# Graph attention and expert layer on one core: two biases carried elsewhere, and a new order of the opening steps

## The diff under test

The value bias is no longer added into `vx`. As the rows of the softmax sum to one, it is added to the message instead: GpSimd multiplies it once by the value command (`bv_cv`), and ScalarE's `message_out` adds it, in an Identity activation with a bias where a Copy was. The query bias, which had a matmul, a copy and a VectorE addition for each part of `qkx`, is added to the small product that makes the key bias. The eight GpSimd additions of `add_bias` and the three VectorE additions of the query bias are gone. The opening steps stand in another order, on TensorE, on ScalarE and on GpSimd, and `first_locals` now waits for a score product.

```diff
@@ GpSimd
+            pool.wait_ge(cmd_ready, CV_OUT)
+            pool.tensor_tensor(bv_cv..., cv..., bias("bv").broadcast_to([128, T_ITER * B]), ALU.mult)
...
-            def add_bias(g):
-                pool.wait_ge(vx_even, g + 1)
-                pool.wait_ge(vx_odd, g + 1)
-                bs = slice(g * GB, (g + 1) * GB)
-                pool.tensor_tensor(vx[:, bs, :], vx[:, bs, :], R("bv").unsqueeze(1).broadcast_to([128, GB, D]), ALU.add)
...
+            def beside_scores(s):
+                if s > 0:
+                    pool.wait_ge(inv_done, s)
+                pool.wait_ge(t_done, s + 1)
+
+            first_context(0)
+            first_locals(0)
             first_context(1)
+            first_locals(1)
             pool.wait_ge(S("spread_ready"), 3 + TYPES)
             place(0)
-            first_locals(1)
-            add_bias(1)
-            pool.wait_ge(v_done, 1)
             key_columns(0, 2)
-            first_products(2)
+            first_context(2)
             place(1)
-            add_bias(2)
             pool.wait_ge(v_done, 2)
             key_columns(0, 3)
-            first_products(3)
+            first_context(3)
+            beside_scores(0)
+            first_locals(2)
             place(2)
...
@@ GpSimd, step
-                if opens(s) and opens(s + 5):
-                    first_products(s + 5)
                 if ahead(t, g, 4):
                     place(s + 4)
-                if opens(s) and opens(s + 5):
-                    add_bias(s + 5)
+                if opens(s) and opens(s + 6):
+                    first_context(s + 6)
+                if opens(s):
+                    pool.wait_ge(v_evac, 2 * (s + 5))
                 if not closing(t):
                     pool.wait_ge(t_done, s + 4)
+                if opens(s) and opens(s + 5):
+                    first_locals(s + 5)
+                if not closing(t):
                     masked_context(s, t, g)
@@ TensorE
-            pe.matmul(PC0[:, 0:TYPES], C("ones"), bq_w1[:, :], start=True, stop=True).then_inc(setup_mm, 1)
...
             x_values(5)
+            v_product(1, 1)
             x_values(6)
-            v_product(1, 1)
             x_values(7)
             local(4)
-            local(5)
-            local(6)
             penalties(0, 0)
             score_products(0)
             turn_parts(1)
-            local(7)
+            local(5)
             pe.wait_ge(in_rest, 32)
             v_product(2, 2)
+            local(6)
             pe.wait_ge(red_done, 1)
             penalties(1, 1)
             score_products(1)
+            local(7)
+            turn_parts(2)
             pe.wait_ge(pl_done, G)
             cond_x(0, U)
-            turn_parts(2)
+            v_product(3, 3)
             cond_x(1, ST[:, 2, :])
-            v_product(3, 3)
@@ VectorE
-            dve.tensor_scalar(bk_w2[:, :], ck_w2..., bias("k"), None, ALU.mult)
+            dve.scalar_tensor_tensor(bk_w2..., ck_w2[:, :, :], bias("k"),
+                                     bq_w1[:, :].unsqueeze(1).broadcast_to(...), ALU.mult, ALU.add)
...
-                dve.tensor_copy(qbias[:, :], PC0[:, 0:TYPES]).then_inc(qbias_ready, 1)
...
-                dve.tensor_tensor(qkx[:, bs, :, 0:TYPES], qkx[:, bs, :, 0:TYPES],
-                                  qbias...broadcast_to([128, (gb - ga) * GB, T_ITER, TYPES]), ALU.add)
...
-            dve.wait_ge(S("vx_ready"), 1)
@@ ScalarE
-                    op = act.activation(msg_s..., M[:, b, :], ACT.Copy, scale=scale)
+                    op = act.activation(msg_s..., M[:, b, :], ACT.Identity, scale=scale, bias=added)
...
             local_out(4)
+            parts_turned(1)
             local_out(5)
+            exps(0)
             local_out(6)
-            parts_turned(1)
             local_out(7)
-            exps(0)
             parts_turned(2)
```

More of the change, by code:

```diff
@@ L45 @@
 BIAS = {n: i for i, n in enumerate(("qin", "pl", "pc", "q", "k", "mu", "cb", "pk", "pv", "qt0", "qt1", "qt2",
-                                    "qt3", "init", "iq", "ik", "ln1g", "ln1b", "bo"))}
+                                    "qt3", "init", "iq", "ik", "ln1g", "ln1b", "bo", "bv"))}
 NW_FIRST = WCOLS["wk"][0]
 RCOLS = {"iv": (0, 128), "bo": (128, 256), "bog": (256, 268), "ln1g": (268, 396), "ln1b": (396, 524),
-         "ln2g": (524, 652), "ln2b": (652, 780), "gate": (780, 792), "bv": (792, 920)}
-NR = 920
+         "ln2g": (524, 652), "ln2b": (652, 780), "gate": (780, 792)}
+NR = 792
 HEADS = 16
@@ L197, in build @@
         cv = sb("cv", [128, T_ITER, B])
+        bv_cv = sb("bv_cv", [128, T_ITER, B])
         bq_w1 = sb("bq_w1", [128, TYPES])
         query_fold = sb("query_fold", [128, 3, TYPES])
-        qbias = sb("qbias", [128, TYPES])
         qk = sb("qk", [128, GB, QK])
@@ L355, in build @@
             "in_w", "in_w2", "in_x", "in_x2", "in_adj", "in_mask", "in_rest", "in_c", "in_bv"))
-        (z_chain, cmd_ready,          ckw2_ready, bqw1_ready, setup_mm, fold_ready,          kbias_ready, qbias_ready, consts_ready, wx_ready, wv_const) = (sem(n) for n in (
+        (z_chain, cmd_ready,          ckw2_ready, bqw1_ready, setup_mm, fold_ready,          kbias_ready, consts_ready, wx_ready, wv_const) = (sem(n) for n in (
              "z_chain", "cmd_ready",
              "ckw2_ready", "bqw1_ready", "setup_mm",
-             "fold_ready", "kbias_ready", "qbias_ready",
+             "fold_ready", "kbias_ready",
              "consts_ready", "wx_ready", "wv_const"))
@@ L377, in S @@
             return sems[name]
-        CMD_MM, PK_MM, PV_MM, QUERY_MM, KBIAS_MM, QBIAS_MM, FIRST_MM = 1, 2, 3, 5, 8, 9, 10
+        CMD_MM, PK_MM, PV_MM, QUERY_MM, KBIAS_MM, FIRST_MM = 1, 2, 3, 5, 8, 9
         FOLD_MM = (4, 6, 7)
@@ L545, in _ @@
                 pool.memset(rows_of(spread)[:, 1 + i, :, :, i], 1.0).then_inc(S("spread_ready"), 1)
+            pool.wait_ge(in_w, 16)
+            pool.wait_ge(cmd_ready, CV_OUT)
+            pool.tensor_tensor(bv_cv[:, :, :].rearrange("p t b -> p (t b)"), cv[:, :, :].rearrange("p t b -> p (t b)"),
+                               bias("bv").broadcast_to([128, T_ITER * B]), ALU.mult).then_inc(S("bvcv_ready"), 1)
             pool.wait_ge(S("u_out"), 1)
@@ L586, in first_locals @@
                 pool.tensor_tensor(plpc[:, g % 2, :], plpc[:, g % 2, :], pl_t[:, cols], ALU.mult).then_inc(plpc_done, 1)
-            def first_products(g):
-                first_context(g)
-                first_locals(g)
-            def add_bias(g):
-                pool.wait_ge(vx_even, g + 1)
-                pool.wait_ge(vx_odd, g + 1)
-                bs = slice(g * GB, (g + 1) * GB)
-                pool.tensor_tensor(vx[:, bs, :], vx[:, bs, :], R("bv").unsqueeze(1).broadcast_to([128, GB, D]), ALU.add)\
-                    .then_inc(S("vx_ready"), 1)
             def place(s):
@@ L611, in _ @@
             pool.wait_ge(S("first_ready"), 1)
-            first_products(0)
-            pool.wait_ge(in_bv, 16)
-            add_bias(0)
+            def beside_scores(s):
[4 more added lines that the diff above has]
+            first_locals(0)
             first_context(1)
+            first_locals(1)
             pool.wait_ge(S("spread_ready"), 3 + TYPES)
             place(0)
-            first_locals(1)
-            add_bias(1)
-            pool.wait_ge(v_done, 1)
             key_columns(0, 2)
-            first_products(2)
+            first_context(2)
             place(1)
-            add_bias(2)
             pool.wait_ge(v_done, 2)
             key_columns(0, 3)
-            first_products(3)
+            first_context(3)
+            beside_scores(0)
+            first_locals(2)
             place(2)
-            add_bias(3)
             pool.wait_ge(v_done, 3)
             key_columns(0, 4)
+            first_context(4)
+            beside_scores(1)
+            first_locals(3)
             place(3)
-            first_products(4)
-            add_bias(4)
+            first_context(5)
+            beside_scores(2)
+            first_locals(4)
             pool.memset(pad_row, 0.0).then_inc(S("spread_ready"), 1)
@@ L900, in _ @@
             pe.wait_ge(S("u_out"), 1)
-            pe.wait_ge(bqw1_ready, 1)
-            pe.matmul(PC0[:, 0:TYPES], C("ones"), bq_w1[:, :], start=True, stop=True).then_inc(setup_mm, 1)
             pe.wait_ge(cmd_ready, CV_OUT)
@@ L1020, in update_message @@
                     .then_inc(mu_done, 1)
-            pe.wait_ge(qbias_ready, 1)
             pe.wait_ge(kbias_ready, 2)
@@ L1462, in _ @@
             dve.wait_ge(ckw2_ready, 1)
-            dve.tensor_scalar(bk_w2[:, :], ck_w2[:, :, :].rearrange("p a i -> p (a i)"), bias("k"), None, ALU.mult)\
+            dve.wait_ge(bqw1_ready, 1)
+            dve.scalar_tensor_tensor(bk_w2[:, :].rearrange("p (a i) -> p a i", i=TYPES), ck_w2[:, :, :], bias("k"),
+                                     bq_w1[:, :].unsqueeze(1).broadcast_to([128, T_ITER * B, TYPES]), ALU.mult, ALU.add)\
                 .then_inc(ckw2_ready, 1)
```

(35 more changed lines are left out.)

## What the kernel has to compute

```python
# part 1: batches of 128 tokens x 128 features, four rounds (T_ITER), four edge types
for t in range(T_ITER):
    cmd = _lin(q_base, w_qt[t], b_qt[t])
    xc  = x_ctx * var_drop
    pl  = _lin(x_loc, w_pl, b_pl);  pc = _lin(xc, w_pc, b_pc)
    x_joint = concatenate([x_loc, xc, pl * pc])
    q = _lin(x_joint, w_q, b_q)
    k = _lin(x_joint, w_k, b_k) * _lin(cmd, w_pk, b_pk)[:, None, :]
    v = _lin(x_joint, w_v, b_v) * _lin(cmd, w_pv, b_pv)[:, None, :]
    # per edge type i: s = (q @ w1_i)[:, :, None] + (k @ w2_i)[:, None, :], where adj == i
    e = where(edge_score > 0, edge_score, 0.2 * edge_score)
    prob = softmax(where(adj > 0, e, -9e15))
    message = einsum('bij,bjd->bid', prob, v)
    x_ctx = _lin(concatenate([xc, message]), w_mu, b_mu)
x = _lin(concatenate([x_loc, x_ctx]), w_cb, b_cb)
# part 2: 16-head attention, layer norm, 8 experts with top-1 routing, layer norm (untouched)
```

## Baseline

| | before |
|---|---|
| median of 3 runs | 526.23 us |
| profiled execution, its own time | 525.87 us |
| its span | 524.1 us |
| TensorE matmul busy | 482.1 us (92%) |
| VectorE busy | 419.5 us (80%) |
| ScalarE busy | 381.2 us (73%) |
| GpSimd busy | 275.6 us (53%) |

### Its profile

The page is one execution under the profiler, slowest core; times in us unless marked ns, Lnnn a source line. Parts: engine busy times, 40 slices in busy tenths (PEclk is TensorE's granted clock), DMA queues, the critical chain, the costliest instruction groups (busy, mean ns, idle before and its releaser), DMA issues. The chain is left out here.

```text
span 524.1 us, 15046 instructions
## 1 busy us (share of the span) xinstructions
PE 482.1 (92%) x4987; PEld 332.5 (63%) x4987; DVE 419.5 (80%) x1160; ACT 381.2 (73%) x1155; POOL 275.6 (53%) x477
## 2 busy tenths in 40 slices
PE   5998889999999999999999999999999988888990
PEld 3765556777767666776545556565555645778990
DVE  2489988888888888899875568787887888897992
ACT  3567688888888888877846667677777756878980
POOL 0485773223233333301913436588887877677774
PEclk9999999999999999999999999999999999999996
DMA  8800799999999200050150000001012411535540
GB/s 345 345 2 3 213 296 304 304 300 305 298 304 301 82 0 0 0 161 2 80 161 2 3 1 3 3 32 43 29 47 57 180 42 62 157 125 152 146 115 9
DMA packets 49957, 65.66 MB, mean 125 GB/s; under 512 B 2510, under 2 KB 45523, under 8 KB 48737
## 3 DMA queue, kind: packets, MB, share of 16 engines
q1 hardware_dynamic: 47104, 58.42, 37.9%
q0 software_dynamic: 2784, 6.37, 3.5%
HBM read 21.04 MB, written 44.19 MB: 124 GB/s over the span
## 5 line engine op out<-in xcount | busy, mean ns | idle before, releaser
L1668 DVE TENSOR_REDUCE nm<-SC 128x8 f32<-128x1024 f32 x64 | 75.4, 1220 | 30.5 <-PE SC L1139 30.0
L2181 ACT ACTIVATE room_p<-ST 128x512 f32<-128x512 f32 (+1 forms) x96 | 64.1, 739 | 34.7 <-PE ST L1158 34.7
L606 POOL TENSOR_TENSOR spread<-parts,units 128x48 bf16<-128x48 bf16 x32 | 8.8, 274 | 124.6 <-DVE parts L1539 124.6
L1564 DVE TENSOR_REDUCE room_w<-SC 128x512 f32<-128x2048 f32 x32 | 73.1, 2283 | 1.0 <-PE SC L968 1.0
L2088 ACT ACTIVATE room_w<-room_w,shift 128x128 f32<-128x128 f32 x128 | 49.8, 390 | 19.5 <-DVE shift L1573 19.4
L2079 ACT ACTIVATE room_w<-ST,cv 128x128 f32<-128x128 f32 x128 | 36.4, 365 | 18.3 <-PE ST L983 18.3
L835 POOL DMA_INDIRECT out<-room_v x39 | 38.4, 984 | 11.9 <-issue 6.7
L983 PEld LDWEIGHTS ST<-room_w 128*128 128x128 f32 x256 | 33.1, 191 | 14.2 <-issue 13.0
L719 POOL DMA_INDIRECT sorted_rows<-room_w,slot_i x32 | 33.7, 1052 | 15.5 <-issue 12.4
L2097 ACT ACTIVATE room_w<-room_w,inv 128x128 f32<-128x128 f32 x128 | 41.0, 407 | 0.1
L936 PE MATMUL ST<-room_w 128*128 128x136 f32 x256 | 40.2, 279 | 0.0
(11 more groups left out here) (312 smaller groups left out, 1334.3 us busy)
## 6 DMA issues: line engine op xcount, KB each, us to landing
sorted_rows<-w SPq DMA_DIRECT2D x8, 4290.0 KB, 37.6
room_v<-sorted_rows SPq DMA_DIRECT2D x39, 130.0 KB
x_t<-xT SPq DMA_DIRECT2D x2, 1024.0 KB, 8.3
ctx_t<-adj SPq DMA_DIRECT2D x1, 2048.0 KB, 17.8
biased_rows<-room_w SPq DMA_DIRECT2D x2, 1024.0 KB, 4.4
room_w<-biased_rows SPq DMA_DIRECT2D x8, 256.0 KB, 3.2
room_w<-mask SPq DMA_DIRECT2D x1, 1536.0 KB, 20.1
w<-weights SPq DMA_DIRECT2D x1, 1356.0 KB, 8.8
```

The source lines that it names most:

```text
L1564: dve.tensor_reduce(logit[:, :, :], SC[:, :, :].rearrange("p b (i m) -> p b m i", i=TYPES), AX_X, ALU.max)\
L1668: dve.tensor_reduce(nm[:, v % 2, 2 * PER_R * pair:2 * PER_R * (pair + 1)], SC[:, 2 * pair:2 * pair + 2, :].rearrange("p r (i n) -> p (r i) ...
L2181: act.activation(ex[:, v % 2, first:last, :], ST[:, first:last, :], ACT.Exp)\
```

## Forecast, written ahead of the run

Up to about 80 us TensorE was not yet the bound; after that it was full. Waits of 4.5 us plus about 1.5 us of gaps made 6 us; half, 3 us, gave 523.2 us, range 520.6 to 526.4 us.

## On the chip

The edit cost 1.4% of the run time.

| | before | after |
|---|---|---|
| median | 525.65 us (10 runs) | 532.52 us (8 runs) |
| lowest to highest | 524.74 to 526.59 us | 531.88 to 536.08 us |
| ratio, 95% interval | | 1.0142 [1.0122, 1.0163] |
| profiled execution, its own time | 525.87 us | 531.01 us |
| its span | 524.1 us | 529.1 us |

What follows compares the result with a forecast made beforehand.

Steps and rivals of the forecast that it cites:

- The bias in the message copy should cost nothing, as ScalarE has slack: ScalarE's message copy: adding the value bias there was to cost no time, as ScalarE has slack.
- From 80 us on TensorE is full, and the rest is only shifted: From 80 us on: TensorE was taken as full, with no idle time, so the rest would only move in time.
- The rest should only be shifted: The kernel after the opening, from 80 us on: only shifted, as TensorE is full there.
- The opening wins about 3 us: Opening steps to about 80 us: TensorE idle time taken away, 3 us of an upper bound of 6 us.
- Some gaps will stay; I count half: Opening: the values-to-turned-parts chain keeps its links and moved products are still needed, so half of 6 us, 3 us.
- The named way to the other side: First steps: GpSimd's local product delays ScalarE's context; with turn_parts(2) ahead of the fourth value product, 2 us more waits, 528.2 us.

## Looking back

### Why the prediction was wrong: a copy with idle time ahead of it paced the loop

The main cause of the slowdown is the second pointer operand of ScalarE's message copy. With that operand alone put into the old kernel the time rose from 525.76 to 531.55 us (ratio 1.0096), and with the copy alone put back in the new kernel it fell from 532.52 to 527.92 us (ratio 1.0142 to 1.0034).

- **"The bias in the message copy should cost nothing, as ScalarE has slack": wrong, and this step decided the sign.** ScalarE was busy 73% of the span and idle 0.8 us ahead of each group of message copies. But the idle time lies in a ring, as the program and the waits in the traces show it: message product on TensorE, message copy and probability copy on ScalarE, turning of the probabilities on TensorE, their copy on ScalarE, the next step's message product. An engine that idles inside such a ring can still be one that the others wait for. Each copy grew from 368 to 455 ns, 0.35 us a step, and most steps grew by 0.12 us (rounds 0 and 3) or 0.25 us (rounds 1 and 2); with the second operand alone put into the old kernel the 32 steps took 5.1 us longer. A copy with a single pointer, whether scale or bias, took the old 368 ns. The Trainium skill ("ScalarE: Activation LUTs", What ACT_TABLE_LOAD costs) says that each `[128,1]` pointer operand of an ACTIVATE adds about 93 ns. The measured 87 ns agrees.
- **"From 80 us on TensorE is full, and the rest is only shifted": wrong.** It was read from the matmul busy time, 8.00 of 8 us. The weight loads of the steps from 100 to 190 us waited for ScalarE's probability copy already before the change, 5.7 us in 13 waits, and 9.4 us in 12 waits after it, while the matmuls counted as busy. That ScalarE's 0.35 us more lengthened the step shows that the step was paced by ScalarE and TensorE together.
- **"The rest should only be shifted", for the second part: also wrong.** All three kernels with GpSimd's new, shorter program (724 instructions instead of 735), the changed one and the two that differ from it in the message copy alone, stall for 2.1 to 2.3 us at the same tile of the attention, ahead of the same indirect store, where GpSimd waits 3.0 to 3.2 us instead of 0.87. With 11 memsets that do nothing useful at its start and the message copy in its old form, the wait was 0.87 us again, and the kernel took 524.72 us (ratio 0.9985) instead of 527.92 (1.0034), worth 2.6 us by the ratios. That it is a late fetch of the program is the likeliest reading, not shown: an instruction packet moves inside the wait where it is long. The Trainium skill ("Advanced Engine Details and Errata", ISA Cache) says that an engine's instruction cache has only two lines; no run here shows their number.
- **"The opening wins about 3 us": right in kind, too large.** The waits of TensorE for placed parts did fall, from 4.5 to 0.3 us, and the leaky operation went from 1.65 to 0.68 us at a moment when GpSimd now stood idle. VectorE's busy time from 20 to 80 us fell from 53.9 to 46.0 us, more than the 4 to 5 us counted on, and the first scores came 2.66 us earlier. But TensorE's idle time from 28 to 90 us, the source of the gain, fell only from 6.5 to 5.0 us. With the longer copy and the stall both taken out, the trace is only 1.4 us ahead at the end of the rounds, and the ratio is 0.9985, with an interval that reaches no difference [0.9967, 1.0003].
- **"Some gaps will stay; I count half": one gap was new, and made by the new order.** The conditioned product of group 1 now stood behind the fourth value product. ScalarE waited 2.5 us for it, its exponentials came late, and VectorE waited 2.3 us for them. With these two products alone in the old order, on top of the old message copy (no value bias) and the 11 memsets, the kernel took 522.92 us (4 runs, ratio 0.9936), and TensorE's idle time from 28 to 90 us was 2.9 us. That is about the gain that was forecast for the whole, but the copy, this pair and the length of GpSimd's program are then not those of the change.
- **The named way to the other side** (GpSimd's local product ahead of the masked context, and the turning ahead of the fourth value product, 2 us more waits and 528.2 us) was not the one that came: TensorE's waits for those local products were 0.8 us, none before. The mechanism that decided, a longer operation in the loop's ring, was named only to be dismissed.

The loss of 7.5 us (1.42% of 525.65) splits by the ratios into 5.7 us for the copy, 2.6 us for the stall and -0.8 us for the rest of the change. The last term is what is left over, so that the sum comes out is no check. A check on the first is the second operand put into the old kernel, 5.0 us by the ratio and 5.8 by the medians; the stalled tile itself was 2.1 to 2.3 us longer in the traces.

Three things stay open. The stall came and went with 11 instructions, but no other count was tried, and that it is a fetch is not shown. The same longer copy costs 0.12 us a step in the written-out rounds and 0.25 us in the rounds that run as a loop; it was not tried why. And in every kernel with the new programs step 18 takes 0.35 us more than it does in the old program with the same message copy (7.25 against 6.89 us with one pointer operand), which nothing here isolates.

### What to carry to other kernels

Before an operation is moved to an engine with slack, find out whether that engine's copies lie in a ring with the pacing engine. Look at the weight-load rows, not only at the matmul rows, and multiply what each instance grows by with the count of instances: 87 ns in 128 copies is 11 us at most, and the 5 us that were paid of it outweighed all that a cleaner opening won. A bias that is folded into a scaled copy is not free. Where a small edit moves the time by 2 us far from what it touches, compare the longest "issue" waits of both traces, and add a few instructions that do nothing at the start to see whether the wait goes by the length of the program.

### What the runs showed of the hardware that was not expected

- A ScalarE copy of 128x128 from the partial sums took 368 ns with one pointer operand, scale or bias, Copy or Identity, and 455 to 457 ns with two.
- GpSimd stood 3.0 to 3.2 us ahead of one indirect store in three kernels with 724 GpSimd instructions, and 0.87 us in those with 735 and 736; 11 one-column memsets at the start, which restore the count, took the stall away.
- TensorE's matmuls counted as busy for 8.00 of 8 us while its weight loads waited for ScalarE: 0.44 us a step at L976 before the change and 0.78 us after (5.7 us in 13 waits, 9.4 us in 12).
